# Handing the block inversions to GpSimd and VectorE in another order, and starting the first merges earlier

## The chip, the cores and the metric

The kernel runs on the 8 cores of one Trainium2 chip; each core works on one of the 8 batch entries, with no exchange between cores. The metric is the device time in microseconds of the slowest core. Five engines of a core run side by side, each through its own list in order: TensorE (PE; weight loads PEld), VectorE (DVE), ScalarE (ACT), GpSimd (POOL) and SyncE (SP), which here only starts DMAs. They wait for each other by semaphores.

## The reference

One layer on x of shape (8, 256, 256), in float32: a mixture of experts, then an attention block with a delta rule, then the same mixture of experts again.

```python
def step(S, inp):                       # once per token, for 16 heads of 128
    qt, kt, vt, gt, bt = inp
    S = S * jnp.exp(gt)[..., None, None]
    kS = jnp.einsum('bhk,bhkv->bhv', kt, S)
    S = S + bt[..., None, None] * (kt[..., :, None] * (vt - kS)[..., None, :])
    ot = jnp.einsum('bhk,bhkv->bhv', qt, S)
    return (S, ot)
...
x = x + 0.5 * _L0_ffn_ref(_layernorm(x), ...)
x = x + _L0_attn_ref(_layernorm(x), ...)   # q, k, v: projection, causal convolution of 4 taps, silu; step; gate; MLP
x = x + 0.5 * _L0_ffn_ref(_layernorm(x), ...)
```

## The kernel before

The 256 tokens of a head are cut into two chunks of 128. Inside a chunk the recurrence becomes matrix products with the inverse of a lower triangular 128x128 matrix. Two heads make a unit (8 units of 4 chunks), two units make a batch (4 batches, z = 0 to 3).

**Front rounds.** Round r projects unit r (PE, line 1067), convolves it (ACT line 976, DVE line 899, POOL line 1753: `sum_v`, the last tap of v), and for unit u = r - 1 builds the triangular matrix `Lt` (DVE line 923) and the scores `Pt` (DVE line 932). Round 8 has no projection left: it ends unit 7. There PE also fills time with products nobody reads (`warm`, line 693), and turns and merges the first inverse.

**Inversion.** The four 32x32 diagonal blocks of each matrix are inverted apart. SP writes them to DRAM (`blocks_out`) and reads a batch back with one block per partition (`blocks_in`, tile `Lb`). The inverse `Yb` is then made in 31 steps j = 0 to 30, each a multiply into `outer` (line 1170) and a subtract from `Yb` (line 1173) that needs the multiply; the next step's multiply needs the subtract. Sizes are at most 128x76. POOL does batches 0 and 1 whole, then the steps of batch 2 from 9 on and of batch 3 from 11 on; DVE does the first 9 of batch 2 and the first 11 of batch 3, spread over its back rounds by `ROUND_STEPS` (`SHARE` says how many). A whole batch goes back through DRAM (`inverses_out`, line 1649) and is read as `flat` (line 1657) and `Y` (line 1661).

**Back rounds.** `turn_inverses` (PE line 773) transposes `flat` of a unit; `merge_pairs`, `finish_pairs`, `merge_halves` and `finish_halves` (PE lines 782, 802 and 804, 813, 821) with copies on ACT between them (lines 833, 840, 848, 861, 867) make the 128x128 inverse from the blocks. In round r PE merges unit r, carries the state through unit r - 1 (lines 1375, 1394, 1411, 1419, 1439) and writes units before. At the end of a round PE turns the inverse of the unit after the next; units 2, 4 and 6 are the first of batches 1, 2 and 3. DVE's `Vn` (line 1223) needs `nk` from ACT (`key_lengths`, line 1285, behind a table load).

The order on every engine is written out by hand. On SP, which works in order, stand: blocks out of units 0 to 7 and blocks in, batch 0 out and in after unit 5, then batch 1 out and in, two MLP weights (lines 1691, 1692; 1 MB each), batch 2 out and in, further weights, batch 3.

Of the kernel before, what the change touches and what calls it, by code (L numbers as in the profile page):

```python
# [34 lines left out]
BATCH = 2  # L35
BATCHES = UNITS // BATCH
POOL_SUMS = 6
INVERT_STEPS = (6, 10, 10)
SHARE = (0, 0, 9, 11)
ROUND_STEPS = ((2, 7, 0, 0), (0, 3, 2, 2), (0, 1, 3, 0))  # L40
FAR_BATCH = 2
PIECES = 8
PIECE = KT * INNER // PIECES
# [78 lines left out]
def allocate(nc, ctx):  # L122
    def sb(name, shape, dt=F32):
        place[name] = -(-nc.sbuf_base // 32) * 32
        return ctx.enter_context(nc.sbuf_tensor(name, shape, dt))
# [126 lines left out]
    g.Lb = [x.rearrange("p (j i) -> p j i", j=SUB) for x in  # L252
            (blocks[:, 0:SUB * SUB], blocks[:, SUB * SUB:], room[:, 0:SUB * SUB])]
    g.Yb = sb("Yb", [P, BATCHES, WIDE, SUB])
    g.outer = [sb(f"outer{i}", [P, SUB * WIDE // 2]) for i in range(2)]
    g.Y = [sb(f"Y{i}", [P, CH, P]) for i in range(YSLOTS)]
    g.flat = [sb(f"flat{i}", [P, SUBS, SUB]) for i in range(YSLOTS)]
    g.TT = sb("TT", [P, CH, 2 * SUB])
# [626 lines left out]
    return u * sum(VECTOR_TAPS) + sum(VECTOR_TAPS[:c]) + (VECTOR_TAPS[c] if steps is None else steps)  # L885


def front_vector(nc, dve, g, S):
    def tap(u, c, step):

# [37 lines left out]
    def scores(u):
        dve.wait_ge(S("KQ"), u + 1)
        dve.wait_ge(S("Kd"), u + 1)  # L930
        dve.wait_ge(S("Lt"), u + 1)
        nc.vector.tensor_tensor(g.Pt[:, u], by_chunk(g.bank[6][:]), g.Pt[:, u], ALU.mult).then_inc(S("QK"), 1)
# [6 lines left out]
    for r in range(1, UNITS + 1):  # L939
        front, u = r < UNITS, r - 1  # L940
        if front:
            tap(r, 0, 0)
        norm_sums(u)
        if front:
            tap(r, 0, 1)
        norm_inverse(u)
        if front:
            tap(r, 0, 2)
        norm_beta(u)
        if front:  # L950
            tap(r, 1, 0)
        lower(u)
        if front:
            tap(r, 1, 1)
            tap(r, 1, 2)
        scores(u)
        if front:
            tap(r, 2, 0)
            tap(r, 2, 1)
            if r >= POOL_SUMS:  # L960
                dve.wait_ge(S("taps"), taps_done(r, 2))
                nc.vector.tensor_tensor(g.conv[2][:], g.conv[2][:], g.second[:], ALU.add).then_inc(S("v_sum"), 1)


def front_scalar(nc, act, g, S):
# [66 lines left out]
    for r in range(1, UNITS + 1):  # L1032
        front, u = r < UNITS, r - 1
        if front:
            tap(r, 0)
        squares(u, g.bank[3], "KT", g.Lt[:, u], g.k2, "k2")
        if front:
            tap(r, 1)
        else:
            copy_inverses(nc, act, g, S, 0)  # L1040
        keys(u)
        silu(u, 2)
        if front:
            silu(r, 0)
        else:
            copy_pairs(nc, act, g, S, 0)
            gate(u)
            key_lengths(nc, act, g, S)
            copy_merged(nc, act, g, S, 0)
        act.wait_ge(S("down"), NE)  # L1050
        squares(u, g.bank[4], "QT", square_room(u), g.q2sum, "q2s")
        if front:
            tap(r, 2)
            silu(r, 1)
            gate(u)
    copy_lower_half(nc, act, g, S, 0)
    copy_halves(nc, act, g, S, 0)
    copy_inverses(nc, act, g, S, 1)


def front_tensor(nc, pe, g, S):
# [35 lines left out]
    for r in range(1, UNITS + 1):  # L1097
        front, u = r < UNITS, r - 1
        if front:
            project(r, 0)  # L1100
        if r == 1:
            project(r, 1)
        wait(pe, S("k2"), u)
        wait(pe, S("Kd"), u)
        if not front:
            warm(nc, g, 7, 3)
        pe.wait_ge(S("qkv_silu"), 3 * u + 2)
        turn(u, g.bank[3], g.kT, "KT")
        wait(pe, S("Lt"), u)
        products(u, g.bank[5], g.kT, "KK")  # L1110
        if not front:
            gate(u)
            pe.wait_ge(S("taps"), taps_done(UNITS - 1, 1))
            turn_inverses(nc, pe, g, S, 0)
        if front and r > 1:
            project(r, 1)
        wait(pe, S("q2s"), u)
        if u == 0:
            pe.wait_ge(S("eg"), 1)
        turn(u, g.bank[4], g.qT, "QT")  # L1120
        if not front:
            merge_pairs(nc, pe, g, S, 0)
        wait(pe, S("QK"), u)
        if u == 0:
            pe.wait_ge(S("Pt"), UNITS)
        products(u, g.bank[6], g.qT, "KQ")
        if not front:
            turn_values(nc, pe, g, S, 0)
            finish_pairs(nc, pe, g, S, 0)
        if front:  # L1130
            project(r, 2)
        if front:
# [15 lines left out]
def vector_steps(z):  # L1150

    return 2 * sum(SHARE[:z + 1])


def pool_steps(z):
    return 2 * sum(SUB - 1 - x for x in SHARE[:z + 1])


def invert(eng, ops, own, outer, g, S, z, j):

    Lb, Y = g.Lb[lb_slot(z)], g.Yb[:, z]
    if j == 0:
        eng.wait_ge(S(f"lb_in{lb_slot(z)}"), (z // 3 + 1) * 16 * SETS)
    elif j == SHARE[z]:
        eng.wait_ge(S("vector_inv"), vector_steps(z))
    width = j // SETS + 1
    shape = [P, width, SUB - 1 - j]
    terms = outer[:, 0:shape[1] * shape[2]].rearrange("b (x i) -> b x i", x=width)
    wait(eng, own.sem, own.count)
    ops.tensor_tensor(terms, spread(Lb[:, j, j + 1:], shape, 1), spread(Y[:, 0:width, j], shape), ALU.mult  # L1170
                      ).then_inc(*own.next())
    own.wait(eng)
    ops.tensor_tensor(Y[:, 0:width, j + 1:], Y[:, 0:width, j + 1:], terms, ALU.subtract).then_inc(*own.next())  # L1173

# [6 lines left out]


def back_vector(nc, dve, g, S):
    turns = [(z, j) for z in range(BATCHES) for j in range(SHARE[z])]
    steps = Steps(S("vector_inv"))

    def some_steps(r, part):

        if r < len(ROUND_STEPS):
            for _ in range(min(ROUND_STEPS[r][part], len(turns))):
                invert(dve, nc.vector, steps, g.outer[1], g, S, *turns.pop(0))

    def add_projected(p, hh):

# [11 lines left out]
    for r in range(UNITS + 3):  # L1208
# [48 lines left out]
                                           in1=g.cq[:, cols(o)], op0=ALU.mult, op1=ALU.add).then_inc(S("eo"), 1)  # L1257
        if 0 <= p < UNITS:
            add_projected(p, 1)
        if r == 0:  # L1260

            dve.wait_ge(S("q2s"), UNITS)
            nc.vector.tensor_scalar(g.cq[:], g.q2sum[:], EPS, float(DH) * EPS, ALU.add, ALU.mult).then_inc(S("cq"), 1)
        some_steps(r, 2)
# [12 lines left out]


def key_lengths(nc, act, g, S):
    nc.scalar.preload_act_table_set(LOG_EXP)  # L1280

    act.wait_ge(S("ssq"), UNITS)
    nc.scalar.activation(g.lnk[:], g.ssq[:], ACT.Ln).then_inc(*g.a.next())
    g.a.wait(act)
    nc.scalar.activation(g.nk[:], g.lnk[:], ACT.Exp, scale=0.5).then_inc(S("nk"), 1)
# [48 lines left out]
def back_tensor(nc, pe, g, S):  # L1334
# [31 lines left out]
    for r in range(1, UNITS + 2):  # L1366
# [49 lines left out]
        if carry:  # L1416
# [156 lines left out]
def program(nc, d):  # L1573
    with ExitStack() as ctx:
# [7 lines left out]
        def _(sp):  # L1582
# [130 lines left out]
        def _(pool):  # L1713
# [137 lines left out]
```

## Time and profile before

| | us |
|---|---|
| median of 3 runs | 245.09 (244.71 to 246.34) |
| the profiled execution | 247.33 |
| span of its slowest core (core 3) | 245.5 |
| spans of its 8 cores | 240.9 to 245.5 |
| busy in the span: PE, DVE, ACT, POOL | 229.4, 175.1, 138.8, 135.8 |

Read the spans first: the cores differ by 4.6 us though they run the same program. Then the chain of work that ended last, which tells which engine's list set the end at each time, and then the stretch from 97 to 156 us by engine.

### The profile page before, as it was taken

What the parts mean: (1) busy time and instruction counts of PE and PEld (TensorE: products, weight loads), DVE (VectorE), ACT (ScalarE), POOL (GpSimd) and SP (SyncE); (2) the same over time, 40 slices, a digit from 0 to 9 for tenths busy, and PEclk for the clock granted to TensorE, in tenths of its full rate; (3) what the DMA queues carried; (4) which work ended last, traced back from release to release, by engine and by line L of the source; (5) the groups of instructions that cost most, each with busy time, mean ns of one, the idle gap of its engine ahead of it and who ended that gap; (6) DMA issues with size and microseconds to landing.
All of it is one profiled execution on the core that took longest, in us unless ns stands there. A gap on an engine that the chain in (4) does not pass through costs nothing.

```text
span 245.5 us, 5578 instructions; the slowest of 8 cores (240.9 to 245.5 us)
## 1 busy us (share of the span) xinstructions
PE 229.4 (93%) x1859; PEld 203.6 (83%) x1859; DVE 175.1 (71%) x471; ACT 138.8 (57%) x496; POOL 135.8 (55%) x315
## 2 busy tenths in 40 slices
PE   6899999998999999999998996999999999989991
PEld 6688986597888888898887985889888789989991
DVE  4566629249999999999674774697896673654673
ACT  2220236599889888988943755368566453341340
POOL 8800008600123887778778777569938608980260
PEclk9999999999999999999999998899999999999998
DMA  4938874003219531053312482732211148000001
GB/s 137 269 77 207 230 214 108 28 1 78 84 40 248 141 89 25 11 110 54 83 35 42 121 254 39 197 84 41 55 44 45 43 102 243 0 0 3 0 5 43
DMA packets 39613, 22.28 MB, mean 91 GB/s; under 512 B 20960, under 2 KB 38560, under 8 KB 39584
## 3 DMA queue, kind: packets, MB, share of 16 engines
q1 hardware_dynamic: 38080, 20.73, 33.8%
q10 hardware_dynamic: 1504, 1.19, 1.7%
q8 instruction: 15, 0.25, 0.5%
q14 instruction: 14, 0.11, 0.2%
HBM read 20.60 MB, written 1.31 MB: 89 GB/s over the span
## 4 chain that ended last, share of the span: by engine, by line
PE 31%; POOL 22%; issue 7%; DVE 7%; DMA 6%; SPq 2%; ACT 1%; DVEq 0%; POOLq 0%
PE bank L104 12%; POOL Yb L1173 10%; POOL outer L1170 10%; PE bank L693 3%; PE bank L1411 2%; PE bank L1439 2%; DMA y_dram<-Yb 2%; DMA l_dram<-Lt 2%; POOL conv L1753 2%; DVE x L412 1%; PE bank L1067 1%; PE bank L1419 1%; DMA Lb<-l_dram 1%; DMA flat<-y_dram 1%; DVE res L1202 1%
## 5 line engine op out<-in xcount | busy, mean ns | idle before, releaser
L899 DVE SCALAR_TENSOR_TENSOR conv<-bank,conv_taps,conv 128x254 f32<-128x254 f32 (+2 forms) x128 | 54.9, 475 | 8.0 <-ACT conv L976 7.3
L1067 PE MATMUL bank<-hT,projections_or_mlp 128*128 128x256 f32 x192 | 45.4, 380 | 0.0
L1067 PEld LDWEIGHTS bank<-hT,projections_or_mlp 128*128 128x128 f32 x192 | 35.3, 190 | 4.4 <-issue 0.2
L1173 POOL TENSOR_TENSOR Yb<-Yb,outer 128x60 f32<-128x60 f32 (+24 forms) x104 | 30.8, 296 | 8.1
L693 PE MATMUL bank<-ident 128*128 128x128 f32 x226 | 30.8, 288 | 2.2 <-POOL ident L1719 2.0
L693 PEld LDWEIGHTS bank<-ident 128*128 128x128 f32 x226 | 28.6, 201 | 2.8 <-POOL ident L1719 2.0
L1170 POOL TENSOR_TENSOR outer<-Lb,Yb 128x60 f32<-128x60 f32 (+24 forms) x82 | 23.6, 288 | 12.6 <-DMA Lb<-l_dram 6.1
L976 ACT ACTIVATE conv<-bank,conv_taps 128x256 f32<-128x256 f32 x48 | 20.6, 493 | 10.2 <-PE bank L1067 10.2
L1753 POOL TENSOR_TENSOR conv<-conv,hc 128x512 f32<-128x512 f32 x6 | 7.6, 1273 | 21.4 <-DVE conv L899 21.4
L412 DVE SCALAR_TENSOR_TENSOR x<-bank,comb,x 128x256 f32<-128x256 f32 x32 | 13.4, 478 | 5.6 <-PE bank L537 4.2
L1202 DVE SCALAR_TENSOR_TENSOR res<-bank,u_fo,res 128x256 f32<-128x256 f32 x32 | 13.9, 477 | 3.6 <-PE bank L104 3.0
L1746 POOL TENSOR_TENSOR masked_decays<-upto,decay 128x512 f32<-128x512 f32 x8 | 8.2, 1040 | 12.6 <-DVE decay L647 11.7
L607 POOL TENSOR_TENSOR hidden_lo<-hc,hidden_hi 128x512 fp32r<-128x512 f32 x4 | 5.1, 1292 | 13.1 <-ACT hidden_hi L493 13.1
L1239 DVE SCALAR_TENSOR_TENSOR hc<-bank,neg_eg,hc 128x128 f32<-128x128 f32 x16 | 4.9, 346 | 7.9 <-PE bank L1411 7.8
L1307 ACT ACTIVATE vT<-conv 128x128 f32<-128x128 f32 x32 | 9.4, 298 | 1.9 <-DVE conv L1275 1.9
L1439 PE MATMUL bank<-conv,Pt 128*128 128x128 f32 x64 | 9.4, 294 | 0.2 <-DVE conv L1250 0.2
L1468 DVE TENSOR_TENSOR act_lo<-hc,act_hi 128x512 fp32r<-128x512 f32 x4 | 5.4, 1351 | 5.5 <-ACT act_hi L1500 5.5
L1439 PEld LDWEIGHTS bank<-conv,Pt 128*128 128x128 f32 x64 | 8.7, 209 | 0.4 <-DVE conv L1250 0.4
L923 DVE SCALAR_TENSOR_TENSOR Lt<-bank,u_cs,Pt 128x128 f32<-128x128 f32 x32 | 8.9, 342 | 0.1
L991 ACT ACTIVATE Lt<-bank 128x128 f32<-128x128 f32 x32 | 8.7, 318 | 0.4 <-PE bank L1074 0.3
L104 PE MATMUL bank<-wo_hi,og_hi 128*128 128x256 f32 x24 | 8.2, 342 | 0.7 <-DVE wo_lo L1268 0.5
L840 ACT ACTIVATE F<-bank 32x128 f32<-32x128 f32 x16 | 4.3, 270 | 7.7 <-PE bank L782 7.6
(262 smaller groups left out, 644.3 us busy)
## 6 DMA issues: line engine op xcount, KB each, us to landing
experts_or_gates<-in_Wa_dram SPq DMA_DIRECT2D x16, 128.0 KB, 4.5
projections_or_mlp<-in_wq_dram SPq DMA_DIRECT2D x8, 256.0 KB, 3.9
projections_or_mlp<-in_wk_dram SPq DMA_DIRECT2D x8, 256.0 KB, 4.4
projections_or_mlp<-in_wv_dram SPq DMA_DIRECT2D x8, 256.0 KB, 5.2
wo<-in_wo_dram SPq DMA_DIRECT2D x8, 256.0 KB, 2.8
Lb<-l_dram SPq DMA_DIRECT2D x12, 128.0 KB, 2.8
experts_or_gates<-in_Wb_dram ACTq DMA_DIRECT2D x4, 256.0 KB, 8.2
wgb<-in_wgb_dram SPq DMA_DIRECT2D x8, 128.0 KB, 5.4
```

Source lines behind the costliest of these rows:

```text
L104: done = nc.tensor.matmul(out, left(a, k), right(b, k), start=(first and i == 0), stop=(last and i == len(passes) - 1), **more)
L412: nc.vector.scalar_tensor_tensor(out=out[:, t, :], in0=down_bank(g, n, e)[:, t * D:(t + 1) * D], scalar=g.comb[:, t, e:e + 1], in1=(x if e ...
L693: nc.tensor.matmul(g.bank[bank][:, 0:P], g.ident[:], g.ident[:], start=True, stop=True)
L899: last = nc.vector.scalar_tensor_tensor(out=out, in0=g.bank[c][:, at:at + T - s], scalar=g.taps[:, c * TAPS + TAPS - 1 - s, u * PER + hh:u ...
L976: last = nc.scalar.activation(room[:, at + s:at + T], g.bank[c][:, at:at + T - s], ACT.Copy, scale=g.taps[:, c * TAPS + TAPS - 1 - s, u * ...
L1067: last = nc.tensor.matmul(g.bank[c][:, hh * T:(hh + 1) * T], g.wqkv[:, u % WSLOTS, c, k, hh * DH:(hh + 1) * DH], g.hT[:, k, :], start=(k = ...
L1170: ops.tensor_tensor(terms, spread(Lb[:, j, j + 1:], shape, 1), spread(Y[:, 0:width, j], shape), ALU.mult).then_inc(*own.next())
L1173: ops.tensor_tensor(Y[:, 0:width, j + 1:], Y[:, 0:width, j + 1:], terms, ALU.subtract).then_inc(*own.next())
L1202: last = nc.vector.scalar_tensor_tensor(out=g.res[:, t, :], in0=g.bank[6 + hh][:, t * D:(t + 1) * D], scalar=g.fo[:, p * CH + j:p * CH + j ...
L1307: last = nc.scalar.activation(g.vT[:, o, j * P:(j + 1) * P], g.O[:, j, :], ACT.Square, accum_out=g.so[:, o * CH + j:o * CH + j + 1])
L1439: last = nc.tensor.matmul(bO[:, j * DH:(j + 1) * DH], g.Pt[:, b, j, :], U[:, j, :], start=True, stop=True)
L1753: nc.gpsimd.tensor_tensor(g.conv[2][:], g.conv[2][:], g.second[:], ALU.add).then_inc(S("v_sum"), 1)
```

## The change

1. **Who inverts what.** DVE does the last nine steps (22 to 30) of batch 1 and, as before, the first eleven of batch 3. POOL does batch 0, batch 1 up to step 21, all of batch 2, and batch 3 from step 11. The number of steps on each engine stays (104 and 20).
2. **Alternation.** The last six steps of batch 0 and the first six of batch 1 go in pairs on POOL: multiply, multiply, subtract, subtract, with two `outer` tiles. All other steps go alone. Each multiply now waits for its own batch's previous subtract; in a step alone it waits beside that for the engine's latest count, as before.
3. **Where DVE's nine stand.** Six before `Vn` of back round 0, three after it. Batch 3's eleven stand in rounds 1 and 2. `sum_v` of unit 5 comes after 25 inversion steps rather than 26.
4. **The first merges.** In front round 8 PE's and ACT's lists are reordered: unit 0's inverse is turned before unit 7's keys, its merges lie between the products of unit 7, and the fillers there fall from 7, 8, 3 and 3 products to 6 and 4.
5. **Scores of unit 7** move from the end of DVE's front to its back round 1, with `cq`; ACT's squares and keys of unit 7 move behind the merge copies. In PE's round 1, unit 2's inverse is turned after the output products (line 1439), not before them.

```diff
-INVERT_STEPS = (6, 10, 10)
-SHARE = (0, 0, 9, 11)
-ROUND_STEPS = ((2, 7, 0, 0), (0, 3, 2, 2), (0, 1, 3, 0))
+INVERT_GROUPS = (6, 10, 9)
+STEPS = SUB - 1
+BESIDE, HANDED, SHARED = 6, 22, 11
+ROUND_STEPS = ((6, 3, 0, 0), (0, 3, 2, 1), (0, 2, 3, 0))
...
+def alone(z, first, last):
+    return [((z, j),) for j in range(first, last)]
+VECTOR_ORDER = alone(1, HANDED, STEPS) + alone(3, 0, SHARED)
+POOL_ORDER = (alone(0, 0, STEPS - BESIDE) + [((0, STEPS - BESIDE + j), (1, j)) for j in range(BESIDE)]
+              + alone(1, BESIDE, HANDED) + alone(2, 0, STEPS) + alone(3, SHARED, STEPS))
...
-        scores(u)
-        if front:
+            scores(nc, dve, g, S, u)
...
+    u = UNITS - 1
+    copy_pairs(nc, act, g, S, 0)
+    silu(u, 2)
+    gate(u)
+    copy_merged(nc, act, g, S, 0)
+    nc.scalar.preload_act_table_set(LOG_EXP)
     copy_lower_half(nc, act, g, S, 0)
+    key_lengths(nc, act, g, S)
     copy_halves(nc, act, g, S, 0)
+    keys(u)
     copy_inverses(nc, act, g, S, 1)
+    act.wait_ge(S("down"), NE)
+    squares(u, g.bank[4], "QT", square_room(u), g.q2sum, "q2s")
...
         if not front:
-            warm(nc, g, 7, 3)
+            warm(nc, g, 6, 3)
+            pe.wait_ge(S("taps"), taps_done(UNITS - 1, 1))
+            turn_inverses(nc, pe, g, S, 0)
         pe.wait_ge(S("qkv_silu"), 3 * u + 2)
         turn(u, g.bank[3], g.kT, "KT")
...
         products(u, g.bank[5], g.kT, "KK")
         if not front:
+            merge_pairs(nc, pe, g, S, 0)
             gate(u)
-            pe.wait_ge(S("taps"), taps_done(UNITS - 1, 1))
-            turn_inverses(nc, pe, g, S, 0)
+            finish_pairs(nc, pe, g, S, 0)
...
         if not front:
-            merge_pairs(nc, pe, g, S, 0)
+            turn_values(nc, pe, g, S, 0)
+            merge_halves(nc, pe, g, S, 0)
...
+    finish_halves(nc, pe, g, S, 0)
     pe.wait_ge(S("taps"), taps_done(UNITS - 1, 2))
-    warm(nc, g, 8, 2)
-    merge_halves(nc, pe, g, S, 0)
-    warm(nc, g, 3, 2)
-    finish_halves(nc, pe, g, S, 0)
-    warm(nc, g, 3, 2)
+    warm(nc, g, 4, 2)
...
+def invert(eng, ops, own, other, order, S, g, outers, group):
...
+    products = []
+    for (z, j), outer in zip(group, outers):
+        Lb, Y = g.Lb[lb_slot(z)], g.Yb[:, z]
+        if j == 0:
+            eng.wait_ge(S(f"lb_in{lb_slot(z)}"), (z // 3 + 1) * 16 * SETS)
+        else:
+            wait(eng, S(other[0]), steps_to(other[1], (z, j - 1)))
+            wait(eng, own.sem, steps_to(order, (z, j - 1)))
+        if len(group) == 1:
+            wait(eng, own.sem, own.count)
+        ops.tensor_tensor(terms(j, outer), ..., ALU.mult).then_inc(*own.next())
+        products.append(own.count)
+    for (z, j), outer, done in zip(group, outers, products):
+        Y = g.Yb[:, z, 0:shape(j)[1], j + 1:]
+        eng.wait_ge(own.sem, done)
+        ops.tensor_tensor(Y, Y, terms(j, outer), ALU.subtract).then_inc(*own.next())
...
-        if r == 0:
+        if r == 1:
+            scores(nc, dve, g, S, UNITS - 1)
             dve.wait_ge(S("q2s"), UNITS)
...
-        if a + 1 < UNITS:
+        if r > 1 and a + 1 < UNITS:
             turn_next(a + 1)
+        if r == 1:
+            turn_values(nc, pe, g, S, a + 1)
...
             last.then_inc(S("Om"), 1)
+        if r == 1:
+            turn_inverses(nc, pe, g, S, a + 1)
...
-                sp.wait_ge(S("inv"), pool_steps(z))
+                wait_inverted(sp, S, (z, STEPS - 1))
```

`steps_to(order, (z, j))` is the count that an engine's semaphore has after that step's subtract, or 0 (no wait) where the step is not in that engine's order; `wait_inverted` waits for whichever engine does a step.

## Rows read from the trace of the kernel before

**Rows 1.** Chain that ended last, around batch 2: start us, us, what

```profile
144.04 4.16 DMA y_dram<-Yb
148.21 3.28 DMA flat<-y_dram
```

**Rows 2.** Stages of POOL: window, length, POOL busy (x instructions), PEclk, DMA share, GB/s

```profile
97.77:98.34 0.57, 0.49 (x2) 1.00 0.00 0
99.57:102.73 3.16, 2.31 (x11) 1.00 0.03 5
102.73:107.11 4.38, 3.44 (x12) 1.00 0.30 48
102.73:109.31 6.58, 5.17 (x19) 1.00 0.43 84
107.11:120.00 12.89, 10.38 (x33) 1.00 0.37 71
126.05:142.14 16.09, 12.72 (x44) 1.00 0.38 80
```

**Rows 3.** Timeline of POOL: start us, us, engine, line, operation, count

```profile
98.34 1.27 POOL L1753 TENSOR_TENSOR conv<-conv,hc 128x512 f32<-128x512 f32 x1
99.57 0.26 POOL L1170 TENSOR_TENSOR outer<-Lb,Yb 128x35 f32<-128x35 f32 x1
...
102.09 0.21 POOL L1170 TENSOR_TENSOR outer<-Lb,Yb 128x8 f32<-128x8 f32 x1
102.37 0.21 POOL L1173 TENSOR_TENSOR Yb<-Yb,outer 128x8 f32<-128x8 f32 x1
102.73 0.24 POOL L1170 TENSOR_TENSOR outer<-Lb,Yb 128x31 f32<-128x31 f32 x1
...
105.62 0.69 POOL L1173 TENSOR_TENSOR Yb<-Yb,outer 128x54 f32<-128x54 f32 x1
```

**Rows 4.** Timeline of DVE: start us, us, engine, line, operation, idle before

```profile
105.47 0.69 DVE L962 TENSOR_TENSOR conv<-conv,hc 128x512 f32<-128x512 f32 x1
...
117.81 0.69 DVE L932 TENSOR_TENSOR Pt<-bank,Pt 128x512 f32<-128x512 f32 x1 [0.62 <-PE bank L1080]
...
120.32 0.69 DVE L1223 TENSOR_TENSOR hc<-bank,u_nk 128x512 f32<-128x512 f32 x1 [0.95 <-ACT u_nk L1285]
...
121.89 0.31 DVE L1170 TENSOR_TENSOR outer<-masked_decays,Yb 128x54 f32<-128x54 f32 x1
...
129.33 0.61 DVE L1239 SCALAR_TENSOR_TENSOR hc<-bank,neg_eg,hc 128x128 f32<-128x128 f32 x2 [1.70 <-PE bank L1411]
```

**Rows 5.** Timeline of SP's DMA issues

```profile
125.93 2.75 SPq L1649 DMA_DIRECT2D y_dram<-Yb  x4
...
136.48 0.43 SPq L1691 DMA_DIRECT2D projections_or_mlp<-in_w_gate_dram  x1
```

**Rows 6.** Timeline of PE around the first turns of a batch

```profile
118.51 2.05 PE L693 MATMUL bank<-ident 128*128 128x128 f32 x16
...
124.47 0.61 PE L1375 MATMUL bank<-hc,Y 128*128 128x128 f32 x4
...
132.18 0.33 PE L773 MATMUL bank<-ident,flat 128*128 128x128 f32 x1 [0.76 <-DMA flat<-y_dram]
...
151.54 0.33 PE L773 MATMUL bank<-ident,flat 128*128 128x128 f32 x1 [2.19 <-DMA flat<-y_dram]
```

**Rows 7.** Unit 4's turn on core 0, in the timeline of PE

```profile
149.31 0.33 PE L773 MATMUL bank<-ident,flat 128*128 128x128 f32 x1 [0.38 <-DMA flat<-y_dram]
```

**Rows 8.** Unit 4's turn on core 7, in the timeline of PE

```profile
151.42 0.33 PE L773 MATMUL bank<-ident,flat 128*128 128x128 f32 x1 [1.39 <-DMA flat<-y_dram]
```

**Rows 9.** Stages of all engines on core 3; the first number after POOL's is PEclk

```profile
152.00:154.00 2.00, 2.00 (x12) 2.00 (x12) 1.47 (x3) 0.75 (x4) 1.69 (x5) 0.51 0.32 48
154.00:156.00 2.00, 2.00 (x25) 1.71 (x24) 1.62 (x3) 0.34 (x2) 1.53 (x7) 0.63 0.75 114
```

**Rows 10.** Stage of all engines on core 7, columns as in Rows 9

```profile
152.00:154.00 2.00, 2.00 (x31) 1.84 (x31) 1.74 (x4) 0.65 (x5) 1.61 (x6) 1.00 0.34 53
```

More of the change, by code:

```diff
@@ L254, in allocate @@
     g.Yb = sb("Yb", [P, BATCHES, WIDE, SUB])
-    g.outer = [sb(f"outer{i}", [P, SUB * WIDE // 2]) for i in range(2)]
+    g.outer = [sb(f"outer{i}", [P, SUB * WIDE // 2]) for i in range(3)]
     g.Y = [sb(f"Y{i}", [P, CH, P]) for i in range(YSLOTS)]
@@ L885, in taps_done, with scores @@
     return u * sum(VECTOR_TAPS) + sum(VECTOR_TAPS[:c]) + (VECTOR_TAPS[c] if steps is None else steps)
+def scores(nc, dve, g, S, u):
+    dve.wait_ge(S("KQ"), u + 1)
+    dve.wait_ge(S("Kd"), u + 1)
+    dve.wait_ge(S("Lt"), u + 1)
+    nc.vector.tensor_tensor(g.Pt[:, u], by_chunk(g.bank[6][:]), g.Pt[:, u], ALU.mult).then_inc(S("QK"), 1)
 def front_vector(nc, dve, g, S):
@@ L926, in lower @@
         last.then_inc(S("Lt"), 1)
[L928 to L932, printed above, removed]
     steps = [(0, c, step) for c in range(3) for step in range(VECTOR_TAPS[c])]
@@ L1035, in front_scalar @@
             tap(r, 0)
+        if not front:
+            copy_inverses(nc, act, g, S, 0)
         squares(u, g.bank[3], "KT", g.Lt[:, u], g.k2, "k2")
@@ L1038, in front_scalar @@
             tap(r, 1)
[L1039 to L1043, printed above, removed]
-            silu(r, 0)
[L1045 to L1052, printed above, removed]
+            keys(u)
+            silu(u, 2)
+            silu(r, 0)
+            act.wait_ge(S("down"), NE)
+            squares(u, g.bank[4], "QT", square_room(u), g.q2sum, "q2s")
             tap(r, 2)
@@ L1055, in front_scalar @@
             gate(u)
+    u = UNITS - 1
+    copy_pairs(nc, act, g, S, 0)
+    silu(u, 2)
+    gate(u)
+    copy_merged(nc, act, g, S, 0)
+    nc.scalar.preload_act_table_set(LOG_EXP)
     copy_lower_half(nc, act, g, S, 0)
+    key_lengths(nc, act, g, S)
     copy_halves(nc, act, g, S, 0)
+    keys(u)
     copy_inverses(nc, act, g, S, 1)
+    act.wait_ge(S("down"), NE)
+    squares(u, g.bank[4], "QT", square_room(u), g.q2sum, "q2s")
 def front_tensor(nc, pe, g, S):
@@ L1126, in front_tensor @@
         products(u, g.bank[6], g.qT, "KQ")
-        if not front:
-            turn_values(nc, pe, g, S, 0)
-            finish_pairs(nc, pe, g, S, 0)
         if front:
@@ L1133, in front_tensor, with steps_to @@
             gate(u)
+    finish_halves(nc, pe, g, S, 0)
     pe.wait_ge(S("taps"), taps_done(UNITS - 1, 2))
-    warm(nc, g, 8, 2)
-    merge_halves(nc, pe, g, S, 0)
-    warm(nc, g, 3, 2)
-    finish_halves(nc, pe, g, S, 0)
-    warm(nc, g, 3, 2)
+    warm(nc, g, 4, 2)
 def lb_slot(z):
     return z % 3
[L1150 to L1173, printed above, removed]
+def steps_to(order, turn):
+    steps = 0
+    for group in order:
+        if turn in group:
+            return steps + len(group) + group.index(turn) + 1
+        steps += 2 * len(group)
+    return 0
@@ new lines, in wait_inverted, with shape, terms @@
+def wait_inverted(eng, S, turn):
+    wait(eng, S("inv"), steps_to(POOL_ORDER, turn))
+    wait(eng, S("vector_inv"), steps_to(VECTOR_ORDER, turn))
+def invert(eng, ops, own, other, order, S, g, outers, group):
+    def shape(j):
+        return [P, j // SETS + 1, SUB - 1 - j]
+    def terms(j, outer):
+        _, width, rest = shape(j)
+        return outer[:, 0:width * rest].rearrange("b (x i) -> b x i", x=width)
+    products = []
[8 more added lines that the diff above has]
+            wait(eng, own.sem, own.count)
+        ops.tensor_tensor(terms(j, outer), spread(Lb[:, j, j + 1:], shape(j), 1),
+                          spread(Y[:, 0:shape(j)[1], j], shape(j)), ALU.mult).then_inc(*own.next())
+        products.append(own.count)
[3 more added lines that the diff above has]
+        ops.tensor_tensor(Y, Y, terms(j, outer), ALU.subtract).then_inc(*own.next())
@@ L1177 @@
 SPLIT_UNITS = UNITS - 2
 def back_vector(nc, dve, g, S):
-    turns = [(z, j) for z in range(BATCHES) for j in range(SHARE[z])]
+    groups = list(VECTOR_ORDER)
     steps = Steps(S("vector_inv"))
@@ L1191, in some_steps @@
         if r < len(ROUND_STEPS):
-            for _ in range(min(ROUND_STEPS[r][part], len(turns))):
-                invert(dve, nc.vector, steps, g.outer[1], g, S, *turns.pop(0))
+            for _ in range(ROUND_STEPS[r][part]):
+                invert(dve, nc.vector, steps, ("inv", POOL_ORDER), VECTOR_ORDER, S, g, g.outer[2:], groups.pop(0))
     def add_projected(p, hh):
@@ L1279, in key_lengths @@
 def key_lengths(nc, act, g, S):
-    nc.scalar.preload_act_table_set(LOG_EXP)
     act.wait_ge(S("ssq"), UNITS)
@@ L1435, in back_tensor @@
             pe.wait_ge(S("QSo"), b + 1)
-            if b == 0:
-                pe.wait_ge(S("QK"), UNITS)
+            pe.wait_ge(S("QK"), b + 1)
             for j in range(CH):
@@ L1639, in blocks_in @@
                 elif z > FAR_BATCH:
-                    sp.wait_ge(S("inv"), pool_steps(lb_slot(z)))
+                    wait_inverted(sp, S, (lb_slot(z), STEPS - 1))
                 for k in range(SETS):
@@ L1762, in _ @@
             sum_v(0)
-            turns = [(z, j) for z in range(BATCHES) for j in range(SHARE[z], SUB - 1)]
+            groups = list(POOL_ORDER)
             steps = Steps(S("inv"))
@@ L1767, in _ @@
                 if u >= 3:
-                    for _ in range(INVERT_STEPS[u - 3]):
-                        invert(pool, nc.gpsimd, steps, g.outer[0], g, S, *turns.pop(0))
+                    for _ in range(INVERT_GROUPS[u - 3]):
+                        invert(pool, nc.gpsimd, steps, ("vector_inv", VECTOR_ORDER), POOL_ORDER, S, g, g.outer,
+                               groups.pop(0))
                 sum_v(u)
-            for z, j in turns:
-                invert(pool, nc.gpsimd, steps, g.outer[0], g, S, z, j)
+            for group in groups:
+                invert(pool, nc.gpsimd, steps, ("vector_inv", VECTOR_ORDER), POOL_ORDER, S, g, g.outer, group)
             split_mlp(nc, pool, g, S)
```

## Prediction, written before the change was run

> **What bounds the kernel now.** I read the spans of the cores, then the chain that ended last, then the stretch from 97 to 156 us by engine. The chain shows one handover that matters. POOL works through batches 0, 1 and 2 without a pause, and its last subtract of batch 2 ends at 142.14 [rows 2]. Only then does SP write the batch out: the landing of the last piece takes 4.16 us from 144.04, the read back 3.28 us from 148.21 [rows 1], and PE turns unit 4 at 151.54 after an idle 2.19 us [rows 6]; on this core the granted clock then fell to 0.51 and 0.63 of full speed for two stages of 2 us [rows 9]; the lower level, 1.2 GHz, held for most of them. Together these cost 2.2 + 2 x 0.49 + 2 x 0.37 = 3.9 us. Other cores wait less, 0.38 us on core 0 and 1.39 us on core 7 [rows 7, 8]. A smaller wait of the same kind stands before unit 2, 0.76 us [rows 6]. So two things can move the end: the time at which POOL ends batch 2, and the time at which PE could use it.
>
> **The pairs.** Six steps of batch 0 and six of batch 1 are 24 instructions. Before, they stood in 0.57 + 3.16 + 4.38 = 8.11 us [rows 2], of which 0.41 us was one subtract held up (0.69 us where its neighbours take 0.28) beside a DVE add of two SBUF tiles [rows 3, 4]. That is 7.70 us. Their busy time is 0.49 + 2.31 + 3.44 - 0.41 = 5.83 us: the rest is the gap of some 0.07 us between one instruction and the next that needs it (102.09 + 0.21 to 102.37) [rows 3]. In a pair no instruction needs its neighbour. What independent neighbours do is seen once: `sum_v` runs 98.34 + 1.27 = 99.61 and the next multiply starts at 99.57, 0.04 us before [rows 3]. So the pairs take about 5.83 - 24 x 0.04 = 4.9 us, a gain of 2.8 us. The bounds are 0 (the gap stays whatever stands next) and 2.8. I take 2.8, since the `sum_v` row is the case. The Trainium skill bears on this: Perfetto Trace Analysis, on the GPSIMD engine instruction, says that a span of GpSimd in a profile is unreliable and start-to-start spacing should be used. By spans set end to end the gain would be 7.70 - 5.83 = 1.9 us, by spacing 2.8; the overlap in the row agrees with the page.
>
> **The exchange of nine steps.** Batch 1's steps 22 to 30 leave POOL: they stood from 120.00 to 126.05, 6.05 us. Batch 2's steps 0 to 8 come: the same steps of batch 1 took 6.58 - 0.41 = 6.17 us [rows 2]. POOL loses 0.1 us. The hold-up of 0.41 us by DVE's add stays, only beside other steps.
>
> **The second wait.** A multiply alone now waits twice, for its own batch's last subtract and for the engine's latest count. For every step but a batch's first this is the same count of the same semaphore. The trace has no such case. Bounds: 0, and the price of two different waits, seen where batch 1 begins: 102.37 + 0.21 = 102.58 to 102.73, 0.15 us against the ordinary 0.07 [rows 3], so 0.07 us each. Up to the end of batch 2 there are 24 + 16 + 30 = 70 such multiplies: 4.9 us. I take 0. The ordinary multiply waits once for just this count, and a second look at a count that is there already is nearer to that row than a wait for another semaphore. This is my least certain choice, and its other end is a rival.
>
> **Sum on POOL.** 142.14 - 2.8 + 0.1 = 139.4: batch 2 is done 2.7 us earlier. Batch 1's step 21 ends at 120.00 - 2.8 = 117.2.
>
> **DVE's nine.** DVE is free after unit 7's `Lt` at about 117.2, for the scores (0.69 us at 117.81) have gone [rows 4]. It meets step 21's end just then. An instruction of 54 elements beside a busy POOL takes 0.31 us [rows 4], some 0.34 with the gap, smaller ones less: six steps some 3.5 us, to 120.7. `Vn` follows, where it stood at 120.32 before [rows 4]; it is some 0.4 us later, and covers the 1.28 us table load and `nk` only just. Three small steps then end batch 1 at 122.7. SP wrote it out at 125.93 before [rows 5], so units 2 and 3 come 3.2 us earlier, and the 0.76 us before unit 2 goes. The move costs nothing in the sum as long as DVE ends before PE has merged unit 0.
>
> **PE's and ACT's front round 8.** The merges of unit 0 fill places where 16 of the filler instructions stood at 118.51 [rows 6]. I estimate the unit's inverse at 120.2; `Vn` is done at 121.3, and PE, which waits for it, starts back round 1 at 122, against 124.47 before [rows 6]: 2.4 us earlier. ACT's squares, now behind the copies of unit 1, hold its pair copy and leave about 2.0 of that. The output products ahead of unit 2's turn cover the 0.76 us there. So PE reaches unit 4's turn 2.0 + 0.8 = 2.8 us earlier, and batch 2's blocks still come last, by about as much as before. Batch 0 ends at about 103.5, not at 102.58 [rows 3], for its last steps share POOL with batch 1's; its read back is needed only when unit 7's keys are ready, and without that cover this would cost at most the 0.9.
>
> **Scores and `cq` in round 1.** 0.69 us and a small instruction on DVE, in a round in which it waits for PE, 1.70 us at one place [rows 4]; nobody needs unit 7's scores before its own output products. Nothing in the sum.
>
> **DMAs.** No transfer is added. The 1 MB weights go out behind units 2 and 3, at 136.48 before [rows 5], now about 3 us earlier, ahead of batch 2 as before. The write of batch 2 queues beside them as it did (4.16 us for its last piece [rows 1]). A little gain is possible here (batch 1, without weights, went from 125.93 to PE's use at 132.18, 6.25 us [rows 5, 6]; batch 2 needed 9.4); I count none.
>
> **The sum.** Everything behind unit 4's turn hangs on it and moves as one, batch 3 too (its first eleven steps on DVE end 2.7 us earlier, and SP issues it behind transfers that wait for PE). So 2.7 us. From the profiled execution 247.3 - 2.7 = 244.6. That execution is 2.2 us above the median of the runs (its slowest core lost 1.7 us to the clock), and the gain doesn't hang on the clock, so I take 245.1 - 2.7 = 242.4.
>
> **The rivals.**
>
> *The second wait is paid (0.33).* Then batch 2 ends at 139.4 + 4.9 = 144.3, 2.2 us late. The gap at 102.73 speaks for it; that it is one semaphore against it. Step 21 ends at 120.0, as before; DVE gets to `Vn` 3 us later than before, and round 1 starts 0.5 us late. The weights go out where they did, so the write passes them later and gains perhaps 0.8: unit 4 comes 1.4 us late. PE then waits 2 us on more cores, and as on core 3 one of them may see the clock fall, 1.7 us, of which I count a third. Together 245.1 + 1.4 + 0.5 = 247.0, between 245.6 and 248.3. It turns into a loss from 2.7 / 70 = 0.04 us a multiply.
>
> *The alternation gives nothing (0.10).* The gap stays although nothing is needed. Batch 2 ends at 142.2: no change, 245.2; with the second wait paid too, 249 (half of this case).
>
> *The clock falls at the handover (0.10).* Fewer fillers leave PE idle near 121 while it waits for `Vn`. Against it: the 0.76 us before unit 2 brought no fall, nor did core 7's 1.39, where the clock stays at 1.00 [rows 8, 10]. Price 1.7 us [rows 9], of which the wait for unit 4 hides about 0.5: 243.6. The Trainium skill (TensorE: Matmul & The Clock Gate, Part 1) says that idle time takes the clock down, which speaks against taking fillers out; the fall behind core 3's 2.19 us agrees.
>
> **How the numbers follow.** My forecast has 0.47, with 241.4 to 243.6 for itself: it loses 0.9 us if the paired instructions stand end to end without the overlap (7.70 - 5.83 = 1.9 for 2.8), and wins 1 if the write passes the weights sooner. Within 1% of 245.09, about what a measurement here can tell from no change, is 242.6 to 247.5. Of the forecast 0.30 lies below, 0.17 within; of the paid wait 0.20 within, 0.13 above; of the idle alternation 0.05 within, 0.05 above; of the clock 0.02 below, 0.08 within. So faster 0.32, same 0.50, slower 0.18. The range 241.5 to 247.8 leaves out about 0.04 below, 0.10 of the paid wait's upper part and the 249.
>
> **What would show it.** In the changed profile: POOL's starts in the pairs 0.2 us apart; steps alone with gaps of 0.07 us (0.15 would be the paid wait); POOL's first step of batch 2 near 117.3 and its last near 139.4; DVE at step 22 without a long wait; line 1375 first near 122; line 773 for unit 4 near 148.8 on the slowest core, still with a DMA as its releaser. The prediction is wrong if the starts in the pairs stay 0.3 us apart, if batch 2 is earlier but unit 4's turn isn't, if PE becomes last there, or if `Vn` holds round 1.

## The result and the profile after

The changed kernel takes 248.28 us (median, 247.63 to 249.82), the kernel before 245.16 beside it: a ratio of 1.012, 95% interval 1.0097 to 1.0144. It is 1.2% slower, where 242.4 was forecast. The profiled execution took 249.82 us; its slowest core is core 7.

On some chips one die or both ran whole executions at a lower clock, mostly 0.88, whatever the kernel; the times below leave such executions out, and where few were left only the dies at full clock are read, by the longest span of a die's four cores (median of these: "die span"), beside that of the kernel before on the same chip.

POOL first. Timeline of POOL on core 7 of the changed kernel: start, duration, engine, line, operation, count (x2 is a pair of neighbours in one row).

```profile
101.90 0.47 POOL L1196 TENSOR_TENSOR outer<-Lb,Yb 128x42 f32<-128x42 f32 x2
102.32 0.48 POOL L1202 TENSOR_TENSOR Yb<-Yb,outer 128x42 f32<-128x42 f32 x2
...
106.35 0.46 POOL L1202 TENSOR_TENSOR Yb<-Yb,outer 128x8 f32<-128x8 f32 x2
106.95 0.27 POOL L1196 TENSOR_TENSOR outer<-Lb,Yb 128x50 f32<-128x50 f32 x1
107.30 0.27 POOL L1202 TENSOR_TENSOR Yb<-Yb,outer 128x50 f32<-128x50 f32 x1
107.72 0.27 POOL L1196 TENSOR_TENSOR outer<-Lb,Yb 128x48 f32<-128x48 f32 x1
...
121.10 0.24 POOL L1196 TENSOR_TENSOR outer<-masked_decays,Yb 128x31 f32<-128x31 f32 x1
...
145.74 0.21 POOL L1202 TENSOR_TENSOR Yb<-Yb,outer 128x8 f32<-128x8 f32 x1
```

The pairs do what was forecast: 24 instructions start some 0.21 us apart and take 106.95 - 101.90 = 5.05 us, where 7.70 stood before (8.11 less the hold-up of 0.41) [rows 2]. But each step alone now has a gap of 107.72 - 107.57 = 0.15 us ahead of its multiply; the gap ahead of the subtract is still 0.08. Before, the gap ahead of a multiply was 103.38 - 103.30 = 0.08 us; the 0.07 of the prediction is the one ahead of a subtract [rows 3]. The kernel before, core 3:

```profile
103.05 0.25 POOL L1173 TENSOR_TENSOR Yb<-Yb,outer 128x31 f32<-128x31 f32 x1
103.38 0.23 POOL L1170 TENSOR_TENSOR outer<-Lb,Yb 128x30 f32<-128x30 f32 x1
```

The trace of the changed kernel has a semaphore instruction of its own in the longer gap; POOL has 100 of these in all, 12 in the trace of the kernel before. Batch 2 ends at 145.95 on core 7 and at 144.6 in the median of the eight cores; before at 142.14 on the profiled core [rows 2] and 142.6 in the median.

What follows is in the chain that ended last (start, us, what; SPq is SP issuing; pieces up to 0.3 us at the dots and up to 0.04 us between the other lines are left out):

```profile
145.74 0.22 POOL Yb L1202
...
146.57 0.60 SPq L1681
147.21 1.58 SPq L1681
148.83 2.00 DMA y_dram<-Yb
150.84 3.42 DMA flat<-y_dram
154.30 0.48 PE bank L783
```

The path is that of [rows 1], later. PE's waits on core 7 and, below the dots, on core 2 (line, what it waited for: us, times, longest), and then stages of core 7 (length, five engines' busy time, and after POOL's the granted clock, DMA share, GB/s):

```profile
PE bank L783 <- DMA flat<-y_dram: 3.1, 1, 3.1
...
PE bank L801 <- DVE hc L1252: 1.4, 1, 1.4
```

```profile
152.00:154.00 2.00, 0.00 (x0) 0.00 (x0) 0.00 (x0) 0.00 (x0) 1.51 (x5) 0.73 0.38 58
154.00:156.00 2.00, 1.70 (x8) 1.70 (x9) 0.47 (x2) 0.84 (x4) 1.48 (x6) 0.50 0.33 50
156.00:158.00 2.00, 2.00 (x12) 1.77 (x11) 1.69 (x4) 0.00 (x0) 1.48 (x5) 0.50 0.59 96
```

Unit 4's turn (line 783, 773 before) waits 1.4 to 3.5 us on all cores, where it was 2.2 at most and nothing on three cores [rows 6 to 8], and behind this wait the clock falls to half speed (1.2 GHz) on six of the eight; before, on one [rows 9]. `Vn` (line 1252) is late too, because DVE must wait for POOL's step 21. DVE's timeline on core 0:

```profile
119.17 0.22 DVE L1196 TENSOR_TENSOR outer<-Lb,Yb 128x54 f32<-128x54 f32 x1 [1.25 <-POOL Yb L1202]
...
122.59 0.68 DVE L1252 TENSOR_TENSOR hc<-bank,u_nk 128x512 f32<-128x512 f32 x1
```

The experiments are read by PE's turns of the units; start in us, median of the eight cores of the profiled execution (e9 and e10 ran on one chip, where the kernel before took 246.6; the changed kernel is e10 there):

| kernel | time | unit 0 | 1 | 2 | 4 | 5 | 6 | 7 |
|---|---|---|---|---|---|---|---|---|
| before | 245.2 | 115.5 | 124.5 | 132.6 | 150.1 | 158.5 | 167.1 | 175.6 |
| changed | 248.3 | 114.1 | 124.3 | 133.2 | 151.9 | 161.2 | 169.8 | 178.4 |
| e1, changed, single waits | 242.6 | 113.0 | 122.3 | 131.0 | 147.0 | 155.5 | 163.9 | 172.4 |
| e2, before, second waits | 251.1 | 117.0 | 126.1 | 136.1 | 155.1 | 163.6 | 172.0 | 180.5 |
| e3, front order alone | 246.7 | 112.6 | 121.7 | 132.7 | 150.7 | 159.0 | 167.4 | 175.8 |
| e4, inversion alone, single waits | 242.9 | 115.8 | 124.8 | 131.7 | 148.5 | 156.8 | 165.2 | 173.7 |
| e9, changed, fillers | 249.1 | 115.3 | 125.2 | 134.0 | 152.4 | 160.8 | 169.8 | 179.0 |
| e10, changed, beside e9 | 248.6 | 115.1 | 124.9 | 134.0 | 152.6 | 161.6 | 169.9 | 178.4 |

### The profile page after: what moved, and what is told of

The parts are those of the page before. It is cut to its first block, busy times and chain, and to the rows that moved or that the text cites. A ratio compares the mean times of both kernels' runs of the same rounds, so it can differ in the third digit from the quotient of the medians.

```text
span 248.0 us, 5640 instructions; the slowest of 8 cores (242.3 to 248.0 us)
## 1 busy us (share of the span) xinstructions
PE 229.5 (93%) x1837; PEld 203.7 (82%) x1837; DVE 173.4 (70%) x471; ACT 139.0 (56%) x496; POOL 135.1 (54%) x315
## 4 chain that ended last, share of the span: by engine, by line
PE 33%; POOL 21%; issue 8%; DMA 6%; DVE 5%; SPq 2%; ACT 1%; POOLq 0%; DVEq 0%; ACTq 0%
PE bank L114 13%; POOL Yb L1202 10%; POOL outer L1196 10%; PE bank L703 3%; PE bank L1469 2%; PE bank L1440 2%; DMA Lb<-l_dram 2%; DMA l_dram<-Lt 2%; PE bank L1081 1%; DMA flat<-y_dram 1%; PE bank L1448 1%; DVE x L422 1%; PE bank L1423 1%; PE bank L1384 1%; PE bank L1416 1%
## 5 line engine op out<-in xcount | busy, mean ns | idle before, releaser
L1202 POOL TENSOR_TENSOR Yb<-Yb,outer 128x60 f32<-128x60 f32 (+21 forms) x104 | 30.8, 299 | 7.2
L703 PE MATMUL bank<-ident 128*128 128x128 f32 x204 | 28.2, 291 | 2.2 <-POOL ident L1751 2.0
L1196 POOL TENSOR_TENSOR outer<-Lb,Yb 128x54 f32<-128x54 f32 (+22 forms) x73 | 20.6, 286 | 15.9 <-DMA Lb<-l_dram 7.2
L703 PEld LDWEIGHTS bank<-ident 128*128 128x128 f32 x204 | 26.4, 205 | 2.7 <-POOL ident L1751 2.0
L1196 POOL TENSOR_TENSOR outer<-masked_decays,Yb 128x60 f32<-128x60 f32 (+24 forms) x31 | 9.2, 295 | 4.4
L1088 PE MATMUL bank<-ident,kT 128*128 128x128 f32 x32 | 5.5, 298 | 4.2 <-ACT kT L996 4.1
L1094 PE MATMUL bank<-kT 128*128 128x128 f32 x64 | 9.3, 293 | 0.0
L1088 PEld LDWEIGHTS bank<-ident,kT 128*128 128x128 f32 x32 | 3.7, 150 | 6.6 <-issue 6.0
L114 PE MATMUL bank<-wo_hi,og_hi 128*128 128x256 f32 x24 | 8.7, 364 | 0.4 <-DVE wo_lo L1298 0.3
```

What stands on the lines that cost most here:

```text
L114: done = nc.tensor.matmul(out, left(a, k), right(b, k), start=(first and i == 0), stop=(last and i == len(passes) - 1), **more)
L703: nc.tensor.matmul(g.bank[bank][:, 0:P], g.ident[:], g.ident[:], start=True, stop=True)
L1094: last = nc.tensor.matmul(bank[:, at], g.kT[:, u, at], x[:, u, at], start=True, stop=True)
L1196: ops.tensor_tensor(terms(j, outer), spread(Lb[:, j, j + 1:], shape(j), 1), spread(Y[:, 0:shape(j)[1], j], shape(j)), ALU.mult).then_inc(* ...
L1202: ops.tensor_tensor(Y, Y, terms(j, outer), ALU.subtract).then_inc(*own.next())
```

## The experiments

**The second wait taken out (e1), and put into the kernel before (e2).**

```diff
# e1, on the changed kernel
-        if len(group) == 1:
+        if len(group) == 1 and (j == 0 or steps_to(order, (z, j - 1)) != own.count):
             wait(eng, own.sem, own.count)
# e2, on the kernel before
+    if j > 0:
+        wait(eng, own.sem, own.count)
     wait(eng, own.sem, own.count)
     ops.tensor_tensor(terms, ..., ALU.mult).then_inc(*own.next())
```

> The changed kernel, with the second wait of a multiply left out wherever it is the same semaphore and the same count as the first (the first steps of batches 0, 2 and 3 and the steps that follow one of the other engine keep it). Theory 1, the second wait took the gain: gaps of 0.07 us between a subtract and the next multiply where the changed kernel has 0.15; 70 multiplies of 0.07 us, so SP writes batch 2 out near 139.5 to 140 us rather than 144 to 146, and the time is 242 to 243.5, faster than both. Rival A, the order at the handover loses it (fewer fillers, the clock, Vn): batch 2 out near 140 as well, but the time stays above 246. Rival B, the second wait costs only part: gaps near 0.11, about 245 to 246.

> The kernel before, with every multiply but a batch's first waiting twice for the same count of the same semaphore. Theory 1: on POOL 82 such multiplies lie before batch 2's last subtract, 0.07 us each, so that it ends about 5.7 us later (near 148), and PE's turn of unit 4 comes 4 to 5.5 us later: 248.5 to 251.5. If the second look at a count that is there costs nothing: 245.2, and gaps of 0.07 us.

> The kernel with single waits beside them: 242.0 to 242.8 on a chip where the kernel before takes 245.2.

e1 took 242.64 us, 0.9907 (0.9867 to 0.9947) of the kernel before; a second time, as e11, 0.9892 (0.9828 to 0.9956). e2 took 251.1, 1.0233 (1.0174 to 1.0292). POOL's timeline in e1 on core 1:

```profile
99.11 0.46 POOL L1196 TENSOR_TENSOR outer<-Lb,Yb 128x42 f32<-128x42 f32 x2
...
104.10 0.27 POOL L1196 TENSOR_TENSOR outer<-Lb,Yb 128x50 f32<-128x50 f32 x1
104.45 0.28 POOL L1202 TENSOR_TENSOR Yb<-Yb,outer 128x50 f32<-128x50 f32 x1
104.81 0.27 POOL L1196 TENSOR_TENSOR outer<-Lb,Yb 128x48 f32<-128x48 f32 x1
...
117.25 0.24 POOL L1196 TENSOR_TENSOR outer<-masked_decays,Yb 128x31 f32<-128x31 f32 x1
...
139.48 0.21 POOL L1202 TENSOR_TENSOR Yb<-Yb,outer 128x8 f32<-128x8 f32 x1
```

and in e2 on core 0, where the same wait twice opens the gap in the old kernel, at the same step that is shown for it above (105.61 + 0.25 = 105.86, then 0.15 to the multiply, where it was 0.08):

```profile
105.61 0.25 POOL L1175 TENSOR_TENSOR Yb<-Yb,outer 128x31 f32<-128x31 f32 x1
106.01 0.24 POOL L1172 TENSOR_TENSOR outer<-Lb,Yb 128x30 f32<-128x30 f32 x1
```

In e1 the gap is 0.08. The 16 steps of batch 1 take 117.25 - 104.10 = 13.15 us, in the changed kernel 121.10 - 106.95 = 14.15, with two hold-ups in each that sum to the same. Fifteen of the gaps in these stretches lost a second wait (the first lies ahead of them, and a batch's first multiply keeps both waits in e1): 1.00 / 15 = 0.067 us for a second look at a count that is there. With 70 of them that is 4.7 us on POOL; in the median of the eight cores batch 2 ends at 144.6 in the changed kernel and at 139.7 in e1. Theory 1 holds in both directions. e2's turn of unit 4 is 5.0 us later than before, as expected; most of its waiting moved to unit 2's turn (2.2 to 3.8 us), for batch 1 is late as well. In e1 DVE meets step 21's end without a wait and `Vn` starts 1.9 us earlier than in the changed kernel; core 0:

```profile
117.41 0.21 DVE L1196 TENSOR_TENSOR outer<-Lb,Yb 128x54 f32<-128x54 f32 x1
...
120.73 0.68 DVE L1252 TENSOR_TENSOR hc<-bank,u_nk 128x512 f32<-128x512 f32 x1
```

PE waits 0 to 0.7 us at unit 4's turn, and no core's clock falls between 100 and 230 us. Of the versions run e1 is the fastest by its median; e4 is within its spread.

**One part alone: the front order (e3), and the inversion with single waits (e4).** e3 is the kernel before with the hunks of `front_tensor`, `front_scalar`, `scores` and PE's round 1; e4 the kernel before with the other hunks and e1's condition.

> The kernel before with the reordering of front round 8 and of PE's back round 1 alone (merges between unit 7's products, 10 filler products for 21, scores and cq in round 1); who inverts what and the waits are those of before. Theory 1: batch 2's inverse still comes last and ends where it did, so 244.5 to 245.8, with a longer wait at unit 4's turn. Rival A (the order at the handover itself loses): above 246.5, with a lower granted clock between 118 and 130 us on most cores.

> The kernel before with the exchange and the pairs alone, each multiply waiting once; the order at the handover is that of before. Theory 1: batch 2 is written out 2 to 2.7 us earlier, PE then has no wait left at unit 4's turn but comes there hardly earlier: 243 to 244.5. Rival C (batch 2's end isn't what PE waits for, or DVE's nine late steps hold Vn back): 245 or more.

e4: 242.94 us, 0.9886 (0.9837 to 0.9936), at the lower edge of what was expected: unit 4's turn is 1.6 us earlier than before, most of it the wait there and at unit 2. e3: 246.7, 1.0044 (1.0002 to 1.0086), hardly clear of no change; theory 1's 244.5 to 245.8 was missed, and rival A's time was met, but not its sign: between 118 and 130 us two cores lost clock, not most. PE comes to unit 1 2.8 us earlier, meets a batch 1 that isn't (unit 2 at 132.7 against 132.6), and then four cores lose clock ahead of or behind unit 2's turn and the other four wait 1.4 to 3.1 us at unit 4. PE's waits on core 4, and stages of core 5 (columns as above):

```profile
PE bank L773 <- DMA flat<-y_dram: 3.9, 2, 3.1
```

```profile
124.00:128.00 4.00, 3.25 (x40) 2.95 (x40) 3.10 (x11) 1.33 (x5) 3.03 (x12) 0.67 0.12 21
128.00:132.00 4.00, 4.00 (x22) 3.54 (x22) 0.61 (x2) 1.38 (x4) 3.18 (x11) 0.50 0.25 39
```

Five of the eight cores lose clock in e3 (two at 125 us, two at 135, one at 151), none in e4. So the front order gains nothing by itself, and may cost 0.4%. With the earlier inverses it brings little: e1 against e4 is 2.5 us earlier at unit 1, 0.7 at unit 2, 1.5 at unit 4 and 1.3 at unit 7 in the two profiles, but e1's profiled execution is 0.6 us below its median and e4's 0.2 above, and the medians differ by 0.3. From unit 1's turn to unit 3's PE idles 0.8 us behind ACT's copies in e1, 0.2 in e4 (core 0), and unit 2's turn stands behind the output products.

**The alternation taken out (e5), doubled (e7), both with single waits.**

```diff
-BESIDE, HANDED, SHARED = 6, 22, 11
+BESIDE, HANDED, SHARED = 0, 22, 11     # e5; 12 in e7, with INVERT_GROUPS = (6, 10, 6)
```

> The kernel with single waits (e1_once) without the alternation: all of POOL's steps go alone, in the same order of batches. Theory 1 (the pairs are worth 2.8 us): batch 2 is written out some 2.7 us later than in e1_once, PE, which waited 0 to 0.7 us at unit 4's turn there, now waits 2 to 3, and some cores lose clock: 245 to 247. If the pairs are worth 1.9 or less (spans end to end): batch 2 1.9 us later, 244 to 245; if they are worth nothing: 242.6.

> The kernel with single waits and twelve pairs for six. Theory 1: batch 2 ends another 2 to 2.8 us earlier, but in e1_once PE already waits only 0 to 0.7 us for it: 242.0 to 242.6, with a tighter spread. If batch 0, whose last twelve steps now share POOL, comes late for unit 0's turn: 243 to 244.

e5 took 249.3 us; its die span is 247.1, 4.0 above that of the kernel before on the chip, where e1's was 2.5 below (240.3 to 242.8). So six pairs decide 6.5 us, not 2.8, read across two chips: the size was missed, and so was the place. PE waits hardly for batch 2; it waits for `Vn`. Waits of PE on core 7, and its stages:

```profile
PE bank L801 <- DVE hc L1252: 2.8, 1, 2.8
```

```profile
122.00:126.00 4.00, 1.31 (x11) 1.08 (x13) 3.58 (x14) 0.66 (x4) 3.14 (x12) 0.94 0.30 96
126.00:130.00 4.00, 4.00 (x52) 3.65 (x53) 2.19 (x8) 2.34 (x14) 3.22 (x11) 0.50 0.25 41
130.00:134.00 4.00, 4.00 (x23) 3.43 (x23) 0.61 (x2) 0.86 (x3) 3.22 (x11) 0.50 0.22 34
134.00:138.00 4.00, 4.00 (x23) 3.88 (x22) 1.85 (x7) 0.83 (x3) 3.14 (x12) 0.50 0.64 98
```

On core 0 step 21 ends at 120.79 (117.00 in e1; POOL's list began 0.9 us later in this execution), DVE waits 2.64 us for it, `Vn` starts at 124.29 (120.73), and behind PE's wait the clock stays at half for 13.7 us on six cores. This is the rival of the clock at the handover, with another cause. The Trainium skill (TensorE: Matmul & The Clock Gate, Part 1) says that idle time takes the clock down; these stages agree.

e7 has a die span of 242.3, 0.8 below the kernel before: better than it, worse than e1. Unit 0's turn now waits for batch 0, whose last twelve steps share POOL, 2.2 to 3.1 us on the six cores that can be read. Timeline of PE on core 4:

```profile
115.13 0.30 PE L783 MATMUL bank<-ident,flat 128*128 128x128 f32 x1 [2.24 <-DMA flat<-y_dram]
```

**Second waits in batch 2 alone (e8).** The condition of e1 with `z == 2 or` ahead.

> The kernel with single waits, but with the second wait in batch 2 alone (30 multiplies on POOL, 0.07 to 0.09 us each: 2.1 to 2.7 us). Nothing of batches 0 and 1 and of Vn changes. If the loss comes by batch 2's end: unit 4's turn 1.5 to 2.5 us later than in e1_once, PE waits 2 to 3 us there, 244.5 to 246.5. If it comes by batch 1 and Vn (rounds 0 and 1): 242.6 to 243.2.

245.2 and 247.6 us; the die span is 243.2 to 243.1 of the kernel before, so the gain of e1 is gone by batch 2's 30 waits alone. Unit 4's turn is 1.6 us later than in e1 (148.6), and unit 5's 2.6, for five cores lose clock between. The wait on the slowest core:

```profile
PE bank L783 <- DMA flat<-y_dram: 3.5, 1, 3.5
```

**Is it the clock? (e6, e9; e10 beside e9.)** Fillers where PE waits, the second waits left in.

```diff
     def turn_next(a):
+        if a == 4:
+            pe.wait_ge(S("Vn"), a)
+            warm(nc, g, 8, 0)
         turn_values(nc, pe, g, S, a)
...
-    warm(nc, g, 4, 2)
+    warm(nc, g, 10, 2)        # e9 alone: end of front round 8
```

> The changed kernel as it is, second waits and all, with eight filler products on PE ahead of unit 4's values and turn, where PE waits 1.5 to 3.1 us for batch 2. They do no other work. If a good part of the loss is the clock that falls behind this wait (1.7 us for each stretch of 3.4 us at half speed): the granted clock stays at 1 there, unit 4's turn comes where it did, and the time is 246.3 to 247.2. If the loss is the lateness alone: 248.0 to 249.

> The changed kernel, second waits and all, with filler products at both places where PE waits longest: eight ahead of unit 4's values and turn, and ten for four at the end of front round 8, where PE waits 0.4 to 1.4 us for Vn of back round 0. If the part of the loss that the forecast of the paid wait did not hold (248.3 against 247.0) is clock lost behind these waits: 246.3 to 247. If lateness alone: 248 to 249.

> The changed kernel itself, beside the two others of this call on one chip: 248.3, with a granted clock of half speed for 3.4 us near unit 4's turn on most cores.

e6 took 246.4 and 249.7 us (die span 1.7 above the kernel before); e9 249.1, 1.0096 (1.0066 to 1.0127); the changed kernel beside it, as e10, 248.58, 1.0103 (1.0052 to 1.0154). So the fillers gain nothing that can be told; of the two expectations lateness alone is the nearer. Yet they do what they should: in e9 no core's clock falls at unit 4, and from its turn to unit 5's it is 8.4 us again where the changed kernel took 10 to 10.8 on the cores that lost clock. What was gained is given back one batch on, where three cores then lose the clock. Timeline of PE on core 5, the slowest of e9, at unit 6's turn, and the stages at unit 4's turn and there:

```profile
172.22 0.33 PE L783 MATMUL bank<-ident,flat 128*128 128x128 f32 x1 [2.46 <-DMA flat<-y_dram]
```

```profile
152.00:156.00 4.00, 3.74 (x43) 3.29 (x42) 2.28 (x5) 1.38 (x6) 3.03 (x9) 1.00 0.34 53
...
164.00:168.00 4.00, 4.00 (x56) 3.47 (x55) 2.86 (x8) 2.28 (x8) 3.09 (x6) 1.00 0.29 54
168.00:172.00 4.00, 1.76 (x17) 1.45 (x16) 1.37 (x5) 2.48 (x13) 3.71 (x8) 1.00 0.21 32
172.00:176.00 4.00, 3.78 (x33) 3.45 (x33) 2.77 (x6) 0.87 (x5) 3.75 (x6) 0.64 0.46 101
```

Batch 3 is late as well, by the same second waits. In the changed kernel the slow clock at unit 4 hides this: core 5 of its profile turns unit 6 at 171.76 without a wait, half a microsecond before e9's core 5 with one.

**Single waits in batch 3 on top of e9 (e13, beside e9's kernel as e14).**

> As e12: the changed kernel with the fillers of e9 and single waits in batch 3 alone. If batch 3 is what the slowest cores wait for once the clock is held: the wait of 1.5 to 2.5 us at unit 6's turn falls below 1.2 us, and the time is 0.8 to 1.5 us under that of e14 on the same chip. If the transfers ahead of batch 3 on SP set its time: both stay, within 0.5 us of e14.

> The kernel of e9 beside e13 on the same chip: 1.009 times the kernel before, with waits of 1.5 to 2.5 us at unit 6's turn on two or three cores.

Die spans: e13 244.2 (four dies), e14 245.0 (seven), the kernel before 242.8. The waits at unit 6 are 0 and 0.5 us on the two cores of e13's profile that can be read, 0 to 1.8 on the six of e14. That points to batch 3's own waits, by 0.8 us, but rests on four dies; it is not settled. A first attempt, e12, left no die span and tells nothing.

## Why the prediction was wrong

**The step that failed** is the second wait: "I take 0". It costs 0.067 us on POOL, 4.7 us where nothing was counted; the bound of 0.07 beside it was nearly the truth. The argument was that a look at a count that is already there is nearest to the ordinary multiply, which waits for just this count. But the ordinary multiply waits once. The row nearest to two waits on one instruction was the other one, at batch 1's first step [rows 3]: its gap of 0.15 us for two different semaphores is the gap that two waits for one count have here, so in these rows the price hangs on the number of waits, not on what they wait for. The point of loss that the rival gave, 0.04 us a multiply, was passed.

**The other terms up to unit 4 came out near their sizes**, as e1 shows with that one term taken out. Pairs: 104.10 - 99.11 = 4.99 us, a gain of 2.7 where 2.8 was forecast; first step of batch 2 at 117.25 (117.3), its last subtract ends at 139.69 (139.4); round 1 starts at 122.12 on core 0 (122); unit 4's turn is at 148.1 on the latest core (148.8), and 3.0 us before that of the kernel before in the median (2.7). Time 242.64 (242.4). Little of this comes from the earlier front: e4, with PE's old front order, takes 242.94. That the pairs gain by spacing, not by spans set end to end, is what the Trainium skill (Perfetto Trace Analysis, on the GPSIMD engine instruction) led to, which advises to time such instructions by the spacing of their starts; the 4.99 us agree.

**The rival of the paid wait** was right in kind and 1.3 us too small: 247.0, measured 248.3, its upper end 248.3. Unit 4's turn was to come 1.4 us late and came 1.8; `Vn` was to cost 0.5 and PE waited 0.4 to 1.4 there. The clock was counted as a third of one core's 1.7 us, and six of eight cores of the profile lost it, the slowest among them. And the sum stopped at unit 4, where batch 3 with twenty more second waits came behind it; e9 shows that without the clock's fall the slowest cores wait there. How the 1.3 us divide between the two is not shown: e9 kept the clock at unit 4 and gained nothing, and e13 settles no more.

**Two covers were named and not priced rightly.** "The move costs nothing in the sum as long as DVE ends before PE has merged unit 0" is true in e1, by little: e5 shows what it costs when step 21 comes later. And the fillers were judged by waits of 0.8 and 1.4 us that brought no fall; with waits of 1.4 to 3.5 us it came on most cores. The trace of the kernel before had a nearer case that was passed over, core 5 at unit 2's turn (timeline of PE, then the stage behind it):

```profile
134.21 0.40 PE L773 MATMUL bank<-ident,flat 128*128 128x128 f32 x1 [1.70 <-DMA flat<-y_dram]
...
134.00:136.00 2.00, 1.79 (x9) 1.79 (x10) 0.00 (x0) 0.54 (x2) 1.61 (x6) 0.58 0.42 67
```

## What to carry to other kernels

A wait took time on the engine that waits, here POOL and DVE, also for a count that was long there: count the waits of a serial chain like its instructions, and leave out one that another already implies. Where an engine's list is started earlier, and what it waits for isn't, the time can come back as idle time, and on TensorE with a slower clock behind it, as in e3. Follow a late producer to the end of its list: in e9 holding the clock at one handover only bared the next.

## What the runs showed of the hardware that was not expected

- A second wait on one instruction for the same semaphore and count took 0.067 us on POOL. On DVE (core 0) a gap of 0.03 us in e1 (118.42 to 118.45) became 0.11 in the changed kernel (120.19 to 120.30).
- POOL's independent instructions of 128x8 to 128x42 elements started 0.19 to 0.22 us apart, though one of 128x42 alone takes 0.27 us and a gap.
- After an idle stretch of 2.8 us the clock stayed at half for 13.7 us while PE was busy all the time (e5); after 3.1 us on core 7 of the changed kernel for 6.8 us, on four of the six cores that lost it there for 3.4.
